# The first stage of a quantised decoder layer rewritten, with Wq rounded on ScalarE and VectorE alone

## The chip, the cores and the metric

The kernel is one program on the eight cores of one Trainium2 chip. Each core has its own engines: TensorE multiplies matrices, VectorE, ScalarE and GpSimd work on tiles of 128 partitions, SyncE issues transfers, and all of them run their own instruction stream, held together by semaphores. The metric is device time in microseconds (us) of the slowest core; lower is better.

## The reference

Four batches of 512 rows by 1,024 columns go through self-attention, cross attention and a layer of experts. Each adds to x. What the change touches is the self-attention, whose weights are rounded to -1, 0 and 1, and whose activations are rounded to eight bits:

```python
def _act_quant(x):
    scale = QB / jnp.clip(jnp.max(jnp.abs(x), axis=-1, keepdims=True), 1e-05, None)
    q = jnp.clip(jnp.round(x * scale), -QB - 1, QB) / scale
def _weight_quant(w):
    scale = 1.0 / jnp.clip(jnp.mean(jnp.abs(w)), 1e-05, None)
    q = jnp.clip(jnp.round(w * scale), -1.0, 1.0) / scale
def _bitlinear(x, w):
    return jnp.einsum('...i,oi->...o', _act_quant(x), _weight_quant(w))
...
normed = _layernorm(hidden_states, ln_w, ln_b)
q = _bitlinear(normed, Wq)   # 1,024 columns, 32 heads of 32
k = _bitlinear(normed, Wk)   # 256 columns, 8 groups
v = _bitlinear(normed, Wv)
q = _rope(q); k = _rope(k)
scores = jnp.einsum('bgrqd,bgkd->bgrqk', qg, k) * scale
attn = jax.nn.softmax(scores, axis=-1)
out = jnp.einsum('bgrqk,bgkd->bgrqd', attn, v)
return _bitlinear(out, Wo)
...
x = x + _L0_attn_ref(_layernorm(x, axis=-1), L0_attn_ln_w, L0_attn_ln_b, L0_attn_Wq, L0_attn_Wk, L0_attn_Wv, L0_attn_Wo)
x = x + _L0_xattn_ref(_layernorm(x, axis=-1), ctx_4096, ctx_4096, ...)
x = x + _L0_ffn_ref(_layernorm(x, axis=-1), ...)
```

The scale of a weight is one number over the whole matrix, so nothing of a weight can be rounded before all of it has been summed.

## The kernel before, in words

Two cores share a batch: each has 256 query rows of its own and works out keys and values for all 512 rows of its batch, as four tiles (`t`) of 128 rows. The program has three stages, each a block of its own with a barrier behind it: `project` (0 to 92.35 us of the profiled execution), `attend` (93.4 to 207) and `finish` (207.9 to 295.1). Within a stage each engine has a list of instructions in an order written out by hand, with waits on semaphores; nothing is reordered.

`project` makes the heads of self-attention. SyncE issues all loads in one queue, in the order in which they are used: x, ln_w and ln_b (each broadcast to 128 partitions, 512 KB), the rows of Wk in their natural order (`nat_k`), the transposed Wv and Wk (`raw_v`, `raw_k`), the eight pieces of Wq (`raw_q`), the eight rows of Wo (`nat_o`). The layer normalisation is shared: VectorE takes mean and variance (`stats`, `ln_factors`), ScalarE normalises (`normalise`), GpSimd multiplies by ln_w (`scale_ln`), VectorE adds ln_b and takes the largest value of a row (`token_scale`), ScalarE rounds to integers by adding a large constant MAGIC (`to_integers`), VectorE subtracts it (`quantise`), TensorE transposes, ScalarE copies the result out of PSUM (`lay_act`).

A weight's scale needs the mean of its absolute values. Because float sums in the reference are taken in a certain spacing, the rows of Wk and Wo are first rounded to a step (`spacing`, `round_row`, line 521), which a guessed mean from one first sum sets (`GUESS_K`, `GUESS_O`); the sum proper is then taken by ScalarE, and TensorE adds over partitions (`total`). With the scale known (`scale_of`), a weight w becomes w*wr + MAGIC (divide), is clipped to MAGIC-1 and MAGIC+1 (clip), and MAGIC is subtracted (limit). Wv and Wk are divided and limited by GpSimd and clipped by VectorE. Of Wq's eight pieces ScalarE divides six and VectorE two, VectorE clips eight, GpSimd limits seven, and VectorE the last one. `turn` is the rotary embedding (three operations on VectorE, then an addition on GpSimd); each head is then kept as a high and a low half in fp16 (`keys_high`, `keys_low`, `queries_high`, `queries_low`).

`attend` goes through 64 steps, a pair of heads and one tile of keys in each: maxima on VectorE (line 1048), Exp on ScalarE (`exps`, line 972), the low half of the result on VectorE (line 1052) or GpSimd, the products on TensorE. Beside them run 14 pieces of weights for later: they come into a ring of three buffers (`raw`) in the order of `STREAM`, and are split into two halves or, for Wo, rounded. `finish` is the cross attention and the experts.

## Time and profile before

| what | us |
|---|---|
| median of three runs | 298.87 |
| lowest and highest of them | 298.62, 309.93 |
| the profiled execution | 296.99 |
| its span on the slowest core (of 291.0 to 295.1) | 295.1 |
| busy in the span: TensorE, VectorE, ScalarE, GpSimd | 211.1, 232.2, 164.5, 133.8 |

The span is the time from the first to the last instruction of one core; the profiled execution is one of many, and its time lies 1.88 under the median. A time in a row of the trace counts from the start of the span. "DVE" is VectorE, "ACT" ScalarE, "POOL" GpSimd, "PE" TensorE, "SP" SyncE; a "q" behind a name is the engine's queue of issues. Names that begin with `p_` belong to `project`, with `a_` to `attend`, with `b_` to `finish`; a line number is that of the kernel before.

### The profile page before, as it was taken

The page shows a single profiled execution, that of the slowest core. Times are in us where ns is not written, and L with a number is a line of the kernel's source. Part 1 is how long each engine was busy: PE and PEld are TensorE (multiplying, and loading weights), DVE is VectorE, ACT ScalarE, POOL GpSimd, SP SyncE. Part 2 cuts the span into 40 slices and gives each one's busy share as a digit, 9 for nine tenths or more (in the row PEclk, how much of TensorE's full clock was granted, in tenths as well). Part 3 has the DMA queues.
Part 4 walks back from the last instruction along what each step waited for, and adds up shares of the span by engine and source line. Part 5 has one row for each costly group of instructions (what it writes and reads, how often), then busy time and mean ns, then how long its engine had stood idle before and what let it go on. Part 6 is the DMA issues. An engine that isn't in the chain of part 4 may idle for free. (4 is left out here: it accounts for less than half of the span.)

```text
span 295.1 us, 5052 instructions; the slowest of 8 cores (291.0 to 295.1 us)
## 1 busy us (share of the span) xinstructions
PE 211.1 (72%) x1947; PEld 129.0 (44%) x1947; DVE 232.2 (79%) x476; ACT 164.5 (56%) x240; POOL 133.8 (45%) x100
## 2 busy tenths in 40 slices
PE   0000224985498587988988796789898989988885
PEld 0000113331135233555655565344587866654461
DVE  0799988799994678999999989748686366786674
ACT  0046666679373369979989595130797544331330
POOL 0064555139575334996879788000007997000000
PEclk9999999999969779879999999599999999999999
DMA  6799999100000981242332400000499100000003
GB/s 135 232 370 279 300 304 320 77 1 2 0 0 6 282 296 62 74 142 74 91 127 74 143 10 1 2 0 2 123 315 343 76 2 2 0 1 2 0 0 144
DMA packets 12664, 32.58 MB, mean 110 GB/s; under 512 B 5216, under 2 KB 5344, under 8 KB 12000
## 3 DMA queue, kind: packets, MB, share of 16 engines
q1 hardware_dynamic: 12640, 32.25, 34.9%
q8 instruction: 16, 0.26, 0.3%
q14 instruction: 8, 0.07, 0.1%
HBM read 31.18 MB, written 1.05 MB: 109 GB/s over the span
## 5 line engine op out<-in xcount | busy, mean ns | idle before, releaser
L1029 POOL TENSOR_TENSOR a_lo<-a_pt 128x512 f16<-128x512 f32 x41 | 51.6, 1276 | 23.6 <-ACT a_pt L972 23.5
L972 ACT ACTIVATE a_pt<-a_psS,cst 128x512 f32<-128x512 f32 x64 | 41.8, 682 | 9.9 <-PE a_psS L864 9.6
L1048 DVE TENSOR_REDUCE a_nm<-a_psM 128x1 f16<-128x512 f32 x60 | 39.2, 683 | 4.3 <-PE a_psM L836 4.2
L836 PE MATMUL a_psM<-a_st 96*128 96x512 f16 x60 | 24.2, 414 | 7.3 <-DVE a_nm L1048 7.3
L877 PE MATMUL a_psO<-heads,a_pt 128*128 128x33 f16 x256 | 26.0, 181 | 4.0 <-DVE xt L1060 3.9
L864 PE MATMUL a_psS<-a_st 97*128 97x512 f16 x64 | 25.8, 403 | 3.1 <-ACT a_pt L972 2.0
L1499 POOL TENSOR_SCALAR b_raw<-b_raw 128x1024 f32<-128x1024 f32 x8 | 8.5, 1066 | 38.7 <-ACT Wo L1463 38.7
L877 PEld LDWEIGHTS a_psO<-heads,a_pt 128*128 128x128 bf16 x256 | 22.1, 98 | 8.8 <-DVE a_lo L1052 3.6
L879 PE MATMUL a_psO<-heads,a_lo 128*128 128x33 f16 x256 | 25.6, 179 | 0.0
L878 PE MATMUL a_psO<-heads,a_pt 128*128 128x32 f16 x256 | 25.6, 179 | 0.0
L1052 DVE TENSOR_TENSOR a_lo<-a_pt 128x512 f16<-128x512 f32 x23 | 25.2, 1104 | 0.0
L878 PEld LDWEIGHTS a_psO<-heads,a_pt 128*128 128x128 bf16 x256 | 21.2, 99 | 4.9 <-issue 0.6
L276 PE MATMUL p_psW<-p_wguess,p_ones 128*128 128x1 f32 x4 | 1.1, 355 | 30.5 <-ACT p_junk L374 29.2
L879 PEld LDWEIGHTS a_psO<-heads,a_lo 128*128 128x128 f16 x256 | 20.9, 97 | 0.0
L1282 PE MATMUL b_psQ<-b_zT_hi,wq_hi 128*128 128x256 f16 x64 | 17.5, 273 | 0.0
L1282 PE MATMUL b_psQ<-b_zT_hi,wq_lo 128*128 128x256 f16 x64 | 17.4, 273 | 0.0
L1282 PE MATMUL b_psQ<-b_zT_lo,wq_hi 128*128 128x256 f16 x64 | 17.4, 273 | 0.0
L955 ACT ACTIVATE a_st<-a_psT 96x1024 f16<-96x1024 f16 (+1 forms) x16 | 12.8, 801 | 8.2 <-PE a_psT L827 8.2
L1501 POOL TENSOR_TENSOR heads<-b_raw,Wo 128x1024 f16<-128x1024 f32 x8 | 17.0, 2130 | 0.7
L126 PE MATMUL p_psP<-p_Wt 128*128 128x512 f16 x54 | 14.7, 436 | 1.9 <-DVE p_turn_s L555 1.9
L1282 PE MATMUL b_psW<-Wo,b_oT_hi 128*128 128x512 f16 x32 | 12.1, 378 | 3.6 <-DVE b_oT_lo L1516 2.2
L276 PEld LDWEIGHTS p_psW<-p_wguess,p_ones 128*128 128x128 f32 x4 | 1.0, 311 | 30.7 <-issue 29.1
(252 smaller groups left out, 635.7 us busy)
## 6 DMA issues: line engine op xcount, KB each, us to landing
p_raw_q<-wqT SPq DMA_DIRECT2D x8, 512.0 KB, 16.4
a_raw<-woT SPq DMA_DIRECT2D x8, 512.0 KB, 3.5
...
```

The lines of the kernel that those rows point to most:

```text
L126: pe.matmul(bank[:], lhs, rhs, start=True, stop=True)
L836: pe.matmul(bank[:], st[0:96, g % ST_RING, 1 + pr, t * P:(t + 1) * P], st[0:96, g % ST_RING, 0, :], start=True, stop=True).then_inc(m_full, 1)
L864: pe.matmul(psS[step % 2][:], st[0:97, g % ST_RING, 0, c * P:(c + 1) * P], st[0:97, g % ST_RING, 1 + pr, :], start=True, stop=True).then_i ...
L877: pe.matmul(bank[:, t, :], pt_hi[h % 3][:, c, q], Vs[:, c, g, 0:DH + 1], start=(c == 0), stop=False)
L878: pe.matmul(bank[:, t, 0:DH], pt_hi[h % 3][:, c, q], Vs[:, c, g, DH + 1:], start=False, stop=False)
L879: mm = pe.matmul(bank[:, t, :], lo[:, h % 3, c, q], Vs[:, c, g, 0:DH + 1], start=False, stop=(c == NT - 1))
L972: act.activation(pt[:, h % 3, c, :], psS[step % 2][:], ACT.Exp, scale=cst[:, 0:1]).then_inc(s_free, 1)
L1029: ins = pool.tensor_tensor(lo[:, h % 3, c, :], pt[:, h % 3, c, :], pt_hi[h % 3][:, c, :], ALU.subtract)
L1048: dve.tensor_reduce(nm[:, g % 2, t, pr:pr + 1], bank_of(w)[0][:], AX.X, ALU.max, negate=True).then_inc(m_free, 1)
L1052: ins = dve.tensor_tensor(lo[:, h % 3, c, :], pt[:, h % 3, c, :], pt_hi[h % 3][:, c, :], ALU.subtract)
L1282: mm = pe.matmul(bank, l, r, start=(first and i == 0), stop=(last and i == len(terms) - 1))
L1501: pool.tensor_tensor(wout[1][:, k, :], raw[:, k, :], wout[0][:, k, :], ALU.subtract).then_inc(split_lo, 1)
```

## The change

The first stage is written anew, and some of its work goes to the second.

- ln_w and ln_b come as two small tables of 128 by 8 (`lnc`), which TensorE transposes and broadcasts into four banks of PSUM (`psA`). The whole normalisation is on VectorE: `weigh_centred` is (x - mean)*ln_w, `add_bias` is y*rs + ln_b, each one instruction with an operand in PSUM. `ln_factors` works once for all four tiles.
- Rounding the activations goes from ScalarE to GpSimd; `quantise` goes away, TensorE transposes the unrounded fp32 values with MAGIC still in them, and ScalarE's copies out of PSUM subtract it.
- ScalarE sums Wq in four pairs of pieces. Wq is rounded in eight units of two half pieces: ScalarE divides, VectorE clips and subtracts. GpSimd has none of it. The four turns of the keys, on VectorE ahead of Wq's scale before, stand between the units 3 to 6.
- Wq's total comes after the K and V products on TensorE, and 10 and 8 warming products stand ahead of the K and V and of the Q products.
- Wo's eight roundings and eight sums go to `attend`: four roundings ahead of the first maxima, three sums ahead of `lay_max(0)`, the rest in the steps 0 to 9, the total and the scale at step 12. Wo's natural rows are kept in buffers that live on. The stream brings wq and ra first and woT last, over 60 steps instead of 64.
- The scale of the scores is folded into the factors of q and k, so Exp has no scale operand. Half of wq for the cross attention has buffers of its own (`late`).

```diff
-            sp.dma_start(lnw[:], a["ln_w"].partition_broadcast(P)).then_inc(ln_in, 16)
-            sp.dma_start(lnb[:], a["ln_b"].partition_broadcast(P)).then_inc(ln_in, 16)
+            sp.dma_start(lnc[:, 0, :], a["ln_w"]).then_inc(ln_in, 16)
+            sp.dma_start(lnc[:, 1, :], a["ln_b"]).then_inc(ln_in, 16)
...
+            keep_warm(pe, WARM_KEYS, psX, ones[:].bitcast(F16)[:, 0:P], Wt[:, 0, 0:S])
...
+            pe.wait_ge(summed_q, KC // 2)
+            total(TOTAL_Q, [wpart[:, i:i + 1] for i in range(KC // 2)])
+            keep_warm(pe, WARM_QUERIES, psX, Wt[:, 0, 0:P], Wt[:, 0, 0:S])
...
+            for u in range(UNITS_Q):
+                scale_unit(u)
+                if u in (1, 2, 4, 6):
+                    values_high((1, 2, 4, 6).index(u))
...
+            def to_integers(t):
+                pool.wait_ge(tok_scale, t // 2 + 1)
+                pool.tensor_scalar(y[t], y[t], sq[:, t:t + 1], MAGIC, ALU.mult, ALU.add).then_inc(q_magic, 1)
...
-            for k in range(KC - 1):
-                limit(WQ, k, raw_q[:, k, :], Wt[:, k, 2 * KV:])
-            keys_low()
             for i in range(HALF_TURNS):
                 if i < HALF_TURNS - 1:
                     turn_queries(i)
+                if i == 0:
+                    keys_low()
...
+            def weigh_centred(t):
+                dve.scalar_tensor_tensor(y[t], xt[:, t, :], mv[:, t, 0:1], lnw_rows, ALU.subtract, ALU.mult)
...
+            def add_bias(t):
+                ins = dve.scalar_tensor_tensor(y[t], y[t], rs[:, t:t + 1], lnb_rows, ALU.mult, ALU.add)
...
+            def clip_unit(u):
+                dve.wait_ge(rounded_act, u + 1)
+                clip(WQ, unit_in(u))
+                dve.wait_ge(clipped[WQ], u + 1)
+                dve.tensor_scalar(unit_out(u), unit_in(u), MAGIC, None, ALU.subtract).then_inc(limited[WQ], 1)
...
+            for u in range(UNITS_Q):
+                clip_unit(u)
+                if u >= 3 and u < 7:
+                    turn_keys(u - 3)
...
-STREAM = (("woT", KC * D), ("wq", KC * D - LATE), ("ra", KC * (NE + E)))
+STREAM = (("wq", KC * D - LATE), ("ra", KC * (NE + E)), ("woT", KC * D))
+STREAM_STEPS = STEPS - 4
+ROUNDS_EARLY, SUMS_EARLY, SUM_STEPS, TOTAL_AT = 4, 3, (1, 3, 5, 7, 9), 12
...
-                act.activation(pt[:, h % 3, c, :], psS[step % 2][:], ACT.Exp, scale=cst[:, 0:1]).then_inc(s_free, 1)
+                act.activation(pt[:, h % 3, c, :], psS[step % 2][:], ACT.Exp).then_inc(s_free, 1)
...
             lay_stack(1, 0)
+            for j in range(SUMS_EARLY):
+                sum_wo(j)
             lay_max(0)
...
+            for j in range(ROUNDS_EARLY):
+                round_wo(j)
             for w in range(PER_G):
                 maxima(w)
...
+                if step < ROWS_O - ROUNDS_EARLY:
+                    round_wo(ROUNDS_EARLY + step)
+                if step == TOTAL_AT:
+                    dve.wait_ge(wo_total, 1)
+                    weight_scale(dve, ch, wm, wr, WO, wo_sum, D * D).then_inc(wo_scaled, 1)
```

The order on VectorE around the rounding of Wq, before (`p_raw_q` is Wq, `p_Wt` the rounded weights, `p_nat_o` and `Wo` the natural rows of Wo):

```order
L521 TENSOR_SCALAR p_nat_o<-p_nat_o,p_step_o 128x1024 x2
L529 TENSOR_SCALAR p_raw_q<-p_raw_q 128x1024 x3
L621 TENSOR_SCALAR p_raw_q<-p_raw_q,wr 128x1024
L529 TENSOR_SCALAR p_raw_q<-p_raw_q 128x1024 x4
L621 TENSOR_SCALAR p_raw_q<-p_raw_q,wr 128x1024
L529 TENSOR_SCALAR p_raw_q<-p_raw_q 128x1024
L627 TENSOR_SCALAR p_Wt<-p_raw_q 128x1024
L521 TENSOR_SCALAR Wo<-Wo,p_step_o 128x1024 x2
```

The same place now, at one unit of Wq with the turn of a tile of keys behind it (`p_psA` holds the K and V products):

```order
L550 TENSOR_SCALAR p_raw_q<-p_raw_q 128x2x512
L556 TENSOR_SCALAR p_Wt<-p_raw_q 128x2x512
L563 SCALAR_TENSOR_TENSOR p_turn_c<-p_psA,p_sx_k,p_cs 128x256
L564 SCALAR_TENSOR_TENSOR p_turn_s<-p_psA,p_sx_k,p_sn 128x8x16
L565 SCALAR_TENSOR_TENSOR p_turn_s<-p_psA,p_sx_k,p_sn 128x8x16
L570 SCALAR_TENSOR_TENSOR heads<-p_psA,p_sx,heads 128x8x32
```

Each unit has a clip and a subtraction on VectorE, Wo's roundings are gone from here, and the keys are turned between the units.

GpSimd's list for the first stage before, from its first multiplication by ln_w to the first additions of the turned queries:

```order
L437 TENSOR_TENSOR p_y<-p_y,p_lnw 128x1024 x2
L437 TENSOR_TENSOR p_turn_s<-p_turn_s,p_lnw 128x1024 x2
L440 TENSOR_SCALAR p_raw_v<-p_raw_v,wr 128x2048
L440 TENSOR_SCALAR p_raw_k<-p_raw_k,wr 128x2048
L445 TENSOR_SCALAR p_Wt<-p_raw_v 128x8x256
L445 TENSOR_SCALAR p_Wt<-p_raw_k 128x8x256
L450 TENSOR_TENSOR p_turn_c<-p_turn_c,p_turn_s 128x256 x4
L445 TENSOR_SCALAR p_Wt<-p_raw_q 128x1024 x7
L455 TENSOR_TENSOR heads<-p_turn_c,heads 128x32x32
L461 TENSOR_TENSOR p_turn_c<-p_turn_c,p_turn_s 128x512 x2
```

And GpSimd's list now (`p_y` and `p_turn_s` hold the activations):

```order
L450 TENSOR_SCALAR p_raw_v<-p_raw_v,wr 128x2048
L450 TENSOR_SCALAR p_raw_k<-p_raw_k,wr 128x2048
L446 TENSOR_SCALAR p_y<-p_y,p_sq 128x1024 x2
L454 TENSOR_SCALAR p_Wt<-p_raw_v 128x8x256
L454 TENSOR_SCALAR p_Wt<-p_raw_k 128x8x256
L446 TENSOR_SCALAR p_turn_s<-p_turn_s,p_sq 128x1024 x2
L459 TENSOR_TENSOR p_turn_c<-p_turn_c,p_turn_s 128x256 x4
L470 TENSOR_TENSOR p_turn_c<-p_turn_c,p_turn_s 128x512
L464 TENSOR_TENSOR heads<-p_turn_c,heads 128x32x32
```

The multiplications and the seven limits of Wq are gone, four roundings of activations have come between the steps of Wv and Wk, and the low half of the keys (the last row) comes after the first addition of queries instead of before it.

VectorE's list where the second stage begins, before (`a_nm` are the maxima):

```order
L1042 MEMSET a_magic 128x1
L1043 MEMSET a_st 1x4x512
L1048 TENSOR_REDUCE a_nm<-a_psM 128x1 x2
L1048 TENSOR_REDUCE a_nm<-a_psO 128x1 x2
L1048 TENSOR_REDUCE a_nm<-a_psS 128x1 x2
L1048 TENSOR_REDUCE a_nm<-a_psM 128x1 x4
L1079 TENSOR_SCALAR mb<-a_mk 128x128
```

And now:

```order
L1049 MEMSET a_magic 128x1
L1050 MEMSET a_st 1x4x512
L151 TENSOR_SCALAR Wo<-Wo,step_o 128x1024 x4
L1055 TENSOR_REDUCE a_nm<-a_psM 128x1 x2
L1055 TENSOR_REDUCE a_nm<-a_psO 128x1 x2
L1055 TENSOR_REDUCE a_nm<-a_psS 128x1 x2
L1055 TENSOR_REDUCE a_nm<-a_psM 128x1 x4
L1092 TENSOR_SCALAR mb<-a_mk 128x128
L1055 TENSOR_REDUCE a_nm<-a_psM 128x1 x2
L151 TENSOR_SCALAR wq_late_hi<-wq_late_hi,step_o 128x1024
```

Four roundings of Wo stand ahead of the first maxima, and one more after each group of maxima that follows.

## Rows read from the trace of the kernel before

**Rows 1.** Windows: PE, PEld, DVE, ACT, POOL busy (x), PEclk, DMA share, GB/s.

```profile
30.00:50.00 20.00, 5.26 (x37) 4.12 (x37) 17.43 (x32) 12.94 (x15) 11.90 (x5) 1.00 0.98 306
104.00:116.00 12.00, 9.48 (x51) 3.94 (x49) 10.01 (x17) 8.87 (x14) 3.51 (x4) 0.87 0.60 215
140.00:160.00 20.00, 17.68 (x286) 12.31 (x286) 19.83 (x37) 18.12 (x27) 16.67 (x15) 1.00 0.33 93
```

**Rows 2.** DMA issues: KB each, us from issue to landing.

```profile
p_nat_k<-wk_nat SPq DMA_DIRECT2D x1, 1024.0 KB, 14.1
```

**Rows 3.** Timeline (start, duration) of the first stage up to Wk's rounding.

```profile
5.65 0.67 SPq L257 DMA_DIRECT2D p_nat_k<-wk_nat  x1
...
14.61 1.28 ACT L336 ACT_TABLE_LOAD   x1 [14.61 <-DVE p_va L508]
...
27.04 1.90 ACT L374 ACTIVATE p_junk<-p_nat_k 128x2048 bf16<-128x2048 f32 x1
...
29.17 0.56 PE L276 MATMUL p_psW<-p_wguess,p_ones 128*128 128x1 f32 x2 [29.17 <-ACT p_junk L374]
...
32.20 1.53 DVE L521 TENSOR_SCALAR p_nat_k<-p_nat_k,p_step_k 128x1024 f32<-128x1024 f32 x2
```

**Rows 4.** Timeline of VectorE, a reduction from SBUF and a turn from PSUM.

```profile
35.76 1.22 DVE L536 TENSOR_REDUCE p_am<-p_turn_s 128x1 f32<-128x1024 f32 x1
...
79.78 0.73 DVE L553 SCALAR_TENSOR_TENSOR p_turn_c<-p_psP,p_sx,p_cs 128x512 f32<-128x512 f32 x1
```

**Rows 5.** Timeline of VectorE and GpSimd in the first stage.

```profile
11.39 0.17 DVE L505 TENSOR_SCALAR p_va<-p_mv 128x2 f32<-128x2 f32 x1
...
17.30 4.64 POOL L437 TENSOR_TENSOR p_y<-p_y,p_lnw 128x1024 f32<-128x1024 f32 x2 [16.84 <-ACT p_y L336]
...
17.57 2.09 DVE L505 TENSOR_SCALAR p_va<-p_mv 128x2 f32<-128x2 f32 x1
...
39.59 2.79 POOL L440 TENSOR_SCALAR p_raw_k<-p_raw_k,wr 128x2048 f32<-128x2048 f32 x1 [2.03 <-DVE wr L526]
...
63.68 0.68 DVE L529 TENSOR_SCALAR p_raw_q<-p_raw_q 128x1024 f32<-128x1024 f32 x1
```

**Rows 6.** Page part 5: a GpSimd group of the third stage.

```profile
L1499 POOL TENSOR_SCALAR b_raw<-b_raw 128x1024 f32<-128x1024 f32 x8 | 8.5, 1066 | 38.7 <-ACT Wo L1463 38.7
```

**Rows 7.** Timeline of TensorE and VectorE around the K and V products.

```profile
47.54 1.03 PE L283 MATMUL p_psT<-id,p_qi 128*128 128x128 f16 x8 [2.40 <-DVE p_qi L545]
...
50.34 9.77 PE L306 MATMUL p_psP<-p_Wt,p_aT 128*128 128x512 f16 x32
...
54.58 0.48 DVE L553 SCALAR_TENSOR_TENSOR p_turn_c<-p_psP,p_sx,p_cs 128x256 f32<-128x256 f32 x1
...
55.49 0.47 DVE L558 SCALAR_TENSOR_TENSOR heads<-p_psP,p_sx,heads 128x256 f16<-128x256 f32 x1
...
60.76 4.48 PE L126 MATMUL p_psP<-p_Wt 128*128 128x512 f16 x20
```

**Rows 8.** Groups of ScalarE in 93 to 200: count, busy, mean ns, idle before.

```profile
L972 ACT ACTIVATE a_pt<-a_psS,cst 128x512 f32<-128x512 f32 x64 | 41.8, 682 | 9.9 <-PE a_psS L864 9.6
...
L955 ACT ACTIVATE a_st<-a_psT 96x512 f16<-96x512 f16 x8 | 4.7, 584 | 0.5 <-PE a_psT L827 0.5
```

**Rows 9.** Timeline of the first stage's tail, GpSimd and VectorE.

```profile
75.32 2.55 POOL L455 TENSOR_TENSOR heads<-p_turn_c,heads 128x1024 f16<-128x1024 f32 x1
...
75.93 2.49 DVE L627 TENSOR_SCALAR p_Wt<-p_raw_q 128x1024 f16<-128x1024 f32 x1
...
91.67 0.68 DVE L647 TENSOR_TENSOR heads<-p_turn_c,heads 128x512 f16<-128x512 f32 x1
```

**Rows 10.** Timeline of the second stage's start, VectorE and GpSimd.

```profile
93.99 1.76 DVE L1043 MEMSET a_st<- 1x2048 f16 x1 [0.48 <-issue]
...
95.89 1.29 DVE L1048 TENSOR_REDUCE a_nm<-a_psM 128x1 f16<-128x512 f32 x2
...
98.12 0.13 POOL L1023 MEMSET vB_hi<- 64x8 f16 x1
```

More of the change, by code:

```diff
@@ L138, with spacing, round_row, weight_scale @@
 ROWS_K, ROWS_O = KV // P, D // P
+def spacing(dve, ch, steps, pos, mean, total, size):
+    ch.link(dve.tensor_scalar(mean, total, 1.0 / size, None, ALU.mult))
+    ch.link(dve.tensor_scalar(steps, pos, mean, None, ALU.mult))
+    ch.link(dve.tensor_scalar(steps.bitcast(I32), steps.bitcast(I32), EXPONENT, None, ALU.bitwise_and))
+    return dve.tensor_scalar(steps, steps, 1.5, None, ALU.mult)
+def round_row(eng, row, step):
+    return eng.tensor_scalar(row, row, step, step, ALU.add, ALU.subtract)
+def weight_scale(dve, ch, wm, wr, n, total, size):
+    ch.link(dve.tensor_scalar(wm[:, n:n + 1], total, 1.0 / size, EPS, ALU.mult, ALU.max))
+    return dve.reciprocal(wr[:, n:n + 1], wm[:, n:n + 1])
+def rows_of_wo(keep):
+    places = [keep["Wo"]] + keep["late"]
+    rows = [p[:].bitcast(F32).rearrange("p (j n) -> p j n", n=D) for p in places]
+    return [r[:, j, :] for r in rows for j in range(r.shape[1])]
 def project(nc, a, keep):
@@ L270, in _, with total @@
         def _(pe):
-            def total(use, chunks, ready=None):
+            def total(use, chunks):
+                if use == TOTAL_V:
+                    pe.wait_ge(total_read, 1)
+                elif use >= TOTAL_K:
+                    pe.wait_ge(scaled[(WV, WK, WQ)[use - TOTAL_K]], 1)
                 for i, src in enumerate(chunks):
-                    if ready is not None:
-                        pe.wait_ge(*ready[i])
-                    mm = pe.matmul(psW[use % 2][:], ones[:], src, start=(i == 0), stop=(i == len(chunks) - 1))
+                    mm = pe.matmul(psW[:, use:use + 1], ones[:], src, start=(i == 0), stop=(i == len(chunks) - 1))
@@ L329, in _ @@
-            total(TOTAL_O, [wsum[:, WO, j:j + 1] for j in range(ROWS_O)], [(summed[WO], j + 1) for j in range(ROWS_O)])
-            keep_warm(pe, WARM_PROJECT[1], psP[0], Wt[:, 0, 0:P], Wt[:, 0, 0:S])
+            keep_warm(pe, WARM_PROJECT, psT[0], Wt[:, 0, 0:P], Wt[:, 0, 0:S])
         @block.scalar
         def _(act):
-            def normalise(t):
-                act.wait_ge(ln_scale, t // 2 + 1)
-                act.activation(y[t], xt[:, t, :], ACT.Identity, scale=rs[:, t:t + 1], bias=va[:, t:t + 1]).then_inc(xhat, 1)
@@ L771, in pieces_at @@
         def pieces_at(step):
-            return range(max(len(pieces) * step // STEPS, 0), max(len(pieces) * (step + 1) // STEPS, 0))
+            first, last = (min(max(len(pieces) * at // STREAM_STEPS, 0), len(pieces)) for at in (step, step + 1))
+            return range(first, last)
         def wait_piece(eng, i):
@@ L922, in _ @@
                     weigh(h - 2, c)
+                if step == TOTAL_AT:
+                    pe.wait_ge(summed_o, ROWS_O)
+                    for j in range(ROWS_O):
+                        mm = pe.matmul(wo_sum, keep["ones"][:], wsum_o[:, 1 + j:2 + j], start=(j == 0), stop=(j == ROWS_O - 1))
+                    mm.then_inc(wo_total, 1)
                 if CTX_AT <= step < CTX_AT + CTX_STEPS:
@@ L1635, in build @@
             "id32": sb("id32", [P, P], F32),
+            "ones": sb("ones", [P, P], F32),
+            "late": [sb(f"wq_late_{p}", [P, LATE], F16) for p in ("hi", "lo")],
+            "wsum_o": sb("wsum_o", [P, 1 + ROWS_O], F32),
+            "pos_o": sb("pos_o_rows", [P, ROWS_O], F32),
+            "step_o": sb("step_o", [P, ROWS_O], F32),
+            "nat_o_in": [ctx.enter_context(nc.semaphore(f"nat_o_in{j}")) for j in range(ROWS_O)],
             "heads": heads,
```

471 lines of the change are left out of this document (219 added, 252 removed).

## The prediction

> **What bounds the kernel now.** I read the windows first, to see which engine sets the pace of each stage, then the timelines of the first stage in order, then the instruction groups of the second. In the first stage no engine is full: from 30 to 50 us VectorE is busy 17.43 of 20, ScalarE 12.94 and GpSimd 11.90, while the DMA engines are full at 306 GB/s [rows 1]. So its end is a chain: the guessed mean of Wk, the scales of Wv and Wk, their rounding on GpSimd, the K and V products, the sum of Wq, the rounding of Wq, the Q products, the turning of q and k. In the second stage VectorE is busy 19.83 of 20 us between 140 and 160 [rows 1]: work added to it there is paid in full unless it falls into the gaps near the stage's start.
>
> **First stage, part by part** (times from the profiled execution's start). *The way to the scales.* Two broadcasts of 512 KB each go, ahead of the natural rows of Wk in one queue. Those rows were issued at 5.65 and took 14.1 [rows 2, 3], so they are there by 19.75; 1,049 KB less at 306 GB/s is 3.4, so 16.3. ScalarE no longer normalises, so its first sum starts at once: a table load 1.28, then from the start of the sum (27.04) to the end of TensorE's total (29.73) 2.7 [rows 3], which makes 20.3. The spacing (four small operations of 0.17, with their waits 0.8) and two roundings (1.53 for two [rows 3]) give 22.6. Then two bias additions, two reductions. The fused addition with an operand in PSUM has no row at 1,024 columns: it costs between the 1.22 of the reduction over 1,024 columns and twice the 0.73 of the 512-column form that reads PSUM, 1.46 [rows 4]; I take 1.25, since that form has a fixed part which is paid once. Two of each are 5.0, small operations 0.9: Wv's scale at 28.5. Two weighings (2.5) and 0.4: Wk's scale at 31.4. What VectorE did before, statistics and two weighings, it should have done by about 19.3, hidden behind ScalarE's sum; if it is late, each microsecond is one on this chain.
>
> *GpSimd.* The four additions of ln_w leave it (4.64 for two [rows 5]); four roundings to integers come to it, between the steps of Wv and Wk. At 1,066 ns for 1,024 columns [rows 6] Wk's division ends at 31.4 + 2.1 = 33.5, the four conversions cost 4.3, the two subtractions 4.3. VectorE's two clips lie in the same stretch (0.68 for 1,024 columns, so 2.7 for both [rows 5]). Do the two engines wait for each other? A 128x2 operation of VectorE took 0.17 alone, and 2.09 when it met a GpSimd operation that ran from 17.30 [rows 5], so an operation of this kind can wait for one of GpSimd. I take the clips as serial: 33.5 + 11.3 = 44.8 for the last conversion; without any exclusion 42.1. (The Trainium skill, "SBUF — State Buffer", section "Who interferes with whom", says that VectorE's two-port operations and GpSimd exclude each other for a whole instruction, and that a form with one SBUF operand and the other in PSUM does not; by that rule the weighings and additions from PSUM are free of it, and the clips are not, which is the 44.8 as well.)
>
> *TensorE.* The last tile's sixteen transposes are in fp32 now. Eight in fp16 took 1.03 [rows 7]; twice that for fp32 and two copies near 0.58 [rows 8] with their hand-offs make 3.5 (1.6 at the least): 48.3. Ten warming and 32 real products: the 32 took 9.77, so 0.305 each, twenty warming ones 4.48, so 0.224 each [rows 7]; 42 are 9.4 to 12.8, I take 11.2: 59.5, with the first real product at about 50.6, where before it was 50.34 [rows 7]. The chain whose first total comes nine microseconds earlier (20.3 against 29.73) loses them again to the conversions that now stand on GpSimd in front of the transposes. Wq's total and scale, 1.5: 61.0. Bounds: 56.4 (42.1, 9.4 and quick hand-offs) and 66.0 (below).
>
> *Wq.* ScalarE scales eight units of 1,024 columns, 1.2 until the first (half of the 1.90 for 2,048 [rows 3], and a hand-off); VectorE clips and subtracts, 0.68 less overlap each, 1.30 per unit, so 10.4. Four turns of k stand between; one ran from 54.58 to 55.96 [rows 7], 1.38, so 5.5: they were before Wq's scale in the old order and are behind it now. Each can meet one of GpSimd's additions of the turned k; I allow 4×0.5. The last unit is ready 19.1 after the scale, at 80.1 (17.1 without the allowance). In the old order VectorE's last subtraction ended at 78.42 (2.49 from 75.93 [rows 9]), so leaving GpSimd out costs about what the earlier scale gave.
>
> *Tail.* From the last unit: a turn of q 1.45 (0.73 [rows 4] and two halves); keys_low, which the new order puts behind GpSimd's first addition, 2.55 for 1,024 columns [rows 9], and that addition over 512 half of it, 1.27; the third turn waits for both (5.3). Two turns (8.2), the last addition (9.2), two copies of ScalarE near 1.0 (11.1), the last subtraction 0.68 [rows 9], with hand-offs 12.0. So 92.1 against 92.35 (0.68 from 91.67 [rows 9]): a gain of 0.2, with corners of 6.9 gained (56.4 and no allowance) and 5.8 lost.
>
> **Second stage.** *Four roundings of Wo before the first maxima.* Two took 1.53 [rows 3], four 3.0. The maxima started at 95.89, when VectorE had ended its memset of 1.76 from 93.99 [rows 10], so VectorE itself was what they waited for, and all 3.0 are on the path. GpSimd's memsets ran until 98.25 [rows 10]; no row here shows whether they hold VectorE back: if so, the roundings start at 98.25, and the cost is 5.5. I take 4.0, a little nearer to the end without it, since the memset and maxima of VectorE ran under them. Three sums on ScalarE (about 1.0 each, half of 1.90 [rows 3]) end in the time that it idles before the first maxima are laid. *Four more in steps 0 to 3, five sums in steps 1 to 9.* From 104 to 116 VectorE was busy 10.01 of 12, ScalarE 8.87 [rows 1]. 3.06 less 2.0 of gaps is 1.1 at the least; ScalarE's five sums, 5.0 less 3.1 of its gaps, add 1.9 where they do not lie beside VectorE's work: 5.0 at the most. I take 3.0, VectorE's own work, because it runs without a gap later on and what is late there stays late. *Total and scale at step 12*: three small operations on a full VectorE, 0.5 (0 to 1). Sum 7.5, ends 4.1 and 11.5. The stream of weights has the same pieces and ends four steps earlier, and the third stage issues the same instructions on half of wq in other buffers: nothing, since the steps that follow cover the last pieces. If Wo, now last in the stream, comes late to its product, that costs one clip of 1,024 columns, 0.7 [rows 5].
>
> The profiled execution took 296.99 around a span of 295.1, the median is 298.87; I add the difference to the median: 298.87 − 0.2 + 7.5 = **306.2**.
>
> **Rivals.** *Not slower: the engines of the first stage do not get into each other's way* (chance 0.16). It decides at the last conversion: at 42 instead of 45 us, with warm products, Wq's scale is there at 56.4, and the units need 17.1. For it: the operands from PSUM. Against it: GpSimd's division of Wk took 2.79 beside a busy VectorE [rows 5], not twice 1.07 [rows 6]. 298.87 − 6.9 + 7.5 = 299.5. *Exp without its scale operand* (0.14): the scale is folded into q and k, so Exp reads no per-partition operand. Exp took 682 ns, a plain copy of 512 columns 584 [rows 8]; 64 × 0.098 = 6.3. For it: ScalarE is busy 18.12 of 20 [rows 1]. Against it: VectorE at 19.83 comes later. 306.2 − 6.3 = 299.9. (The Trainium skill, "ScalarE: Activation LUTs", section "What ACT_TABLE_LOAD costs", gives about 93 ns for each such operand; 64 of them would be 6.0, and the row of copies agrees.) *Both* (0.06): 293.0 and below with the second stage's lower end, 289.6; this alone is faster. *GpSimd slowed throughout* (0.11): its division of Wk took 2.79 in company, not 2.13 [rows 5, 6]; 8,192 columns at that rate cost 2.6 more, the additions at 1.46 0.8, cold products 1.6, in all 5.0, and 0.8 in the tail: 298.87 + 5.8 + 7.5 = 312.2.
>
> **Numbers.** The forecast has 0.53, and its own range 302.5 to 310.5. The range 297 to 311.5 leaves out the faster case, the slowest and some of the tails of the two middle ones. About 2% is what this measurement can tell from no change: slower above 304.85, faster under 292.9. Some 0.38 of the forecast and 0.11 give 0.49 slower, the rest with both middle rivals 0.45 the same, 0.06 faster.
>
> **What would show it.** Wq's scale near 61 and its last unit near 80; the first stage's end near 92; Exp shorter by a tenth of a microsecond, yet VectorE full; the maxima starting 3 to 5 us later after the stage's start, and the second stage some 7 longer. I am wrong if the scale comes before 57, if the conversions overlap with VectorE's work, or if the second stage grows by less than 4.

## The result and the profile after

The changed kernel takes **310.17 us** (median of 4 runs, 308.44 to 310.86) against 298.75 for the kernel before, a ratio of 1.0394 with a 95% interval of 1.0325 to 1.0462: 11.4 us slower. One of the four runs of the kernel before, 309.93, was in a slower state and is left out of the ratio. The sign is the forecast's; the time is 4.0 above the 306.2 that was forecast, near the upper end of its own range of 302.5 to 310.5.

The first view to read after a whole stage was rewritten is not a row but a division: where does each stage begin? On VectorE's timeline the second stage begins with a tiny memset of `a_magic`. For every core I noted that start and, counted from it, the first maxima, the first Exp, the Exp of steps 8, 16 and 48, and the start of the third stage. The table holds the medians of the eight cores, for all kernels of this study (us).

| kernel | second stage starts | first maxima | first Exp | step 8 | step 16 | step 48 | third stage |
|---|---|---|---|---|---|---|---|
| before | 91.3 | 2.4 | 9.8 | 23.0 | 32.3 | 72.4 | 114.5 |
| after | 89.0 | 6.7 | 15.1 | 32.2 | 43.3 | 86.6 | 128.3 |
| e1_warm | 88.6 | 6.7 | 14.3 | 30.8 | 42.3 | 85.2 | 128.0 |
| e2_keys_first | 82.1 | 6.7 | 15.1 | 32.2 | 43.2 | 86.5 | 127.9 |
| e3_wo_back | 88.7 | 2.4 | 9.8 | 22.4 | 33.4 | 75.6 | 117.4 |
| e4_exp_alone | 90.4 | 2.4 | 9.8 | 22.5 | 31.5 | 73.7 | 116.1 |
| e5_pool_subtracts | 86.1 | 6.7 | 15.1 | 32.2 | 46.1 | 87.5 | 128.8 |
| e6_stream_back | 89.4 | 2.4 | 9.8 | 22.6 | 32.9 | 76.3 | 117.1 |
| e7_both_ends | 82.9 | 2.4 | 9.8 | 22.8 | 34.1 | 76.4 | 118.5 |
| e8_rounds_in_gap | 88.8 | 3.6 | 10.6 | 29.0 | 43.9 | 86.5 | 128.2 |
| e9_64_steps | 84.9 | 2.4 | 9.8 | 22.9 | 31.8 | 72.0 | 114.9 |
| e10_exp_operand | 83.9 | 2.4 | 9.8 | 23.2 | 32.3 | 73.1 | 115.5 |
| e11_sums_stay | 87.4 | 3.2 | 12.5 | 28.3 | 39.6 | 82.7 | 124.5 |

After against before: the first stage ends 2.3 earlier, the second takes 13.8 longer, together 11.5, near the measured 11.4. The agreement is in part chance: the slowest cores of these two profiled executions are 13.9 apart. Within the second stage 9.3 of the 13.8 are lost by step 8.

The medians hide a spread. The cores of one execution run the same program, yet their second stages take 113.8 to 117.4 in the kernel before and 125.8 to 131.0 after, and step 16 comes at about 43 on five cores of the changed kernel and at 46.3 on three. A difference of 2 or 3 us between two rows is not clear of that.

**First stage.** The timeline of the changed kernel's slowest core (core 5: start, duration, then in brackets the idle time before and what ended it), to be set beside [rows 3, 5, 7, 9]:

```profile
20.29 1.91 ACT L396 ACTIVATE p_junk<-p_nat_k 128x2048 bf16<-128x2048 f32 x1
...
33.76 0.16 DVE L547 RECIPROCAL wr<-wm 128x1 f32<-128x1 f32 x1
...
34.09 1.97 POOL L450 TENSOR_SCALAR p_raw_k<-p_raw_k,wr 128x2048 f32<-128x2048 f32 x1 [0.65 <-DVE wr L547]
36.04 4.23 POOL L446 TENSOR_SCALAR p_y<-p_y,p_sq 128x1024 f32<-128x1024 f32 x2
...
43.99 2.21 POOL L446 TENSOR_SCALAR p_turn_s<-p_turn_s,p_sq 128x1024 f32<-128x1024 f32 x2
...
51.21 7.07 PE L340 MATMUL p_psA<-p_Wt,p_aT 128*128 128x512 f16 x32
...
59.39 0.17 DVE L547 RECIPROCAL wr<-wm 128x1 f32<-128x1 f32 x1
...
77.69 0.69 DVE L556 TENSOR_SCALAR p_Wt<-p_raw_q 128x1024 f16<-128x1024 f32 x1
...
83.29 0.75 DVE L563 SCALAR_TENSOR_TENSOR p_turn_c<-p_psX,p_sx_q,p_cs 128x512 f32<-128x512 f32 x1 [2.02 <-POOL heads L464]
```

The chain runs as the prediction has it: Wk's scale, GpSimd's roundings, K and V products, Wq's scale (59.4), the last unit (ends at 78.4), the third turn's wait for the keys' low half. One more row will matter below: VectorE stands idle for 14.07 us ahead of Wq's scale.

```profile
59.20 0.16 DVE L546 TENSOR_SCALAR wm<-p_psW 128x1 f32<-128x1 f32 x1 [14.07 <-PE p_psW L306]
```

**Second stage.** The same core, from its start to the first Exp, to be set beside [rows 10]:

```profile
91.29 1.76 DVE L1050 MEMSET a_st<- 1x2048 f16 x1 [0.48 <-issue]
93.08 4.44 DVE L151 TENSOR_SCALAR Wo<-Wo,step_o 128x1024 f32<-128x1024 f32 x4
96.93 0.66 POOL L1030 MEMSET vB_hi<- 64x8 f16 x1
97.45 1.28 DVE L1055 TENSOR_REDUCE a_nm<-a_psM 128x1 f16<-128x512 f32 x2
...
101.27 1.04 ACT L978 ACTIVATE a_junk<-Wo 128x1024 bf16<-128x1024 f32 x1
...
104.50 1.06 ACT L957 ACTIVATE a_st<-a_psT 1x512 f16<-1x512 f16 x2
105.86 0.60 ACT L967 ACTIVATE a_pt<-a_psS 128x512 f32<-128x512 f32 x1 [0.29 <-PE a_psS L853]
```

Four roundings stand between VectorE's memset and the first maxima, and three sums (3.2, from 101.27) between ScalarE's last stack and the laying of the maxima at 104.50, which the first scores need. The windows answer to [rows 1] (us, then busy PE, PEld, DVE, ACT, POOL with counts, granted clock, DMA share, GB/s):

```profile
30.00:50.00 20.00, 9.34 (x39) 7.42 (x40) 14.78 (x20) 9.68 (x15) 14.08 (x8) 0.52 0.94 300
104.00:116.00 12.00, 8.88 (x36) 3.64 (x37) 8.88 (x14) 8.12 (x15) 3.59 (x3) 0.64 0.43 168
140.00:160.00 20.00, 17.16 (x259) 12.21 (x259) 19.60 (x33) 14.93 (x25) 11.45 (x10) 0.91 0.28 81
```

Two things stand out. VectorE is about as full in 140 to 160 as before. And the granted clock has fallen in all three windows; over 90 to 140 it is 0.56 where the kernel before had 0.86 (a mean over stretches at 1.2 and at 2.4 GHz). The first fence is after, the second before:

```profile
90.00:140.00 50.00, 39.16 (x280) 21.98 (x280) 38.44 (x58) 31.89 (x53) 19.68 (x17) 0.56 0.41 118
```

```profile
90.00:140.00 50.00, 39.75 (x419) 22.93 (x418) 41.91 (x70) 34.58 (x50) 29.02 (x27) 0.86 0.45 138
```

So there are two theories for the second stage. One is the work that moved into it, Wo's roundings, sums, total and scale, paid where it stands. The rival is the clock: TensorE idles while that work is done, is granted half its speed, and the rest of the stage runs late.

### The profile page after: what moved, and what is told of

It is laid out like the page before. It is cut to its first block and busy times, and to the rows that moved or that the text cites. A ratio compares the mean times of both kernels' runs of the same rounds, so it can differ in the third digit from the quotient of the medians.

```text
span 309.0 us, 5035 instructions; the slowest of 8 cores (301.8 to 309.0 us)
## 1 busy us (share of the span) xinstructions
PE 227.5 (74%) x1957; PEld 141.5 (46%) x1957; DVE 225.1 (73%) x451; ACT 155.9 (50%) x236; POOL 115.4 (37%) x93
## 3 DMA queue, kind: packets, MB, share of 16 engines
q1 hardware_dynamic: 11296, 31.08, 32.9%
## 5 line engine op out<-in xcount | busy, mean ns | idle before, releaser
L1036 POOL TENSOR_TENSOR a_lo<-a_pt 128x512 f16<-128x512 f32 x41 | 49.6, 1226 | 39.5 <-ACT a_pt L967 39.4
L967 ACT ACTIVATE a_pt<-a_psS 128x512 f32<-128x512 f32 x64 | 37.2, 594 | 16.0 <-PE a_psS L853 15.4
L825 PE MATMUL a_psM<-a_st 96*128 96x512 f16 x60 | 29.4, 503 | 9.2 <-DVE a_nm L1055 8.5
L853 PE MATMUL a_psS<-a_st 97*128 97x512 f16 x64 | 29.3, 458 | 3.5 <-ACT a_st L957 1.9
L1059 DVE TENSOR_TENSOR a_lo<-a_pt 128x512 f16<-128x512 f32 x23 | 22.3, 972 | 0.0
L950 ACT ACTIVATE a_st<-a_psT 96x1024 f16<-96x1024 f16 (+1 forms) x16 | 12.9, 806 | 12.8 <-PE a_psT L816 12.5
L371 ACT ACTIVATE p_raw_q<-p_raw_q,p_magic,wr 128x1024 f32<-128x1024 f32 x8 | 9.6, 1235 | 9.0 <-DVE wr L547 9.0
L825 PEld LDWEIGHTS a_psM<-a_st 96*128 96x128 f16 x60 | 6.5, 109 | 16.7 <-issue 12.2
L459 POOL TENSOR_TENSOR p_turn_c<-p_turn_c,p_turn_s 128x256 f32<-128x256 f32 x4 | 2.9, 725 | 28.0 <-DVE p_turn_s L565 28.0
L1299 PE MATMUL b_psW<-Wo,b_oT_lo 128*128 128x512 f16 x32 | 12.1, 379 | 0.0
L1299 PE MATMUL b_psW<-heads,b_oT_hi 128*128 128x512 f16 x32 | 12.1, 379 | 0.0
```

What stands on the lines that cost most here:

```text
L825: pe.matmul(bank[:], st[0:96, g % ST_RING, 1 + pr, t * P:(t + 1) * P], st[0:96, g % ST_RING, 0, :], start=True, stop=True).then_inc(m_full, 1)
L853: pe.matmul(psS[step % 2][:], st[0:97, g % ST_RING, 0, c * P:(c + 1) * P], st[0:97, g % ST_RING, 1 + pr, :], start=True, stop=True).then_i ...
L950: act.activation(st[0:96, g % ST_RING, first:first + num, :].rearrange("p a q -> p (a q)"), psT[0:96, 0:num * S], ACT.Copy).then_inc(t_fre ...
L967: act.activation(pt[:, h % 3, c, :], psS[step % 2][:], ACT.Exp).then_inc(s_free, 1)
L1036: ins = pool.tensor_tensor(lo[:, h % 3, c, :], pt[:, h % 3, c, :], pt_hi[h % 3][:, c, :], ALU.subtract)
L1059: ins = dve.tensor_tensor(lo[:, h % 3, c, :], pt[:, h % 3, c, :], pt_hi[h % 3][:, c, :], ALU.subtract)
```

## The experiments

Each ratio is against the kernel before in the same session (298.27 for the first four, 297.95 for e5 to e8, 297.90 for e9 and e10, 297.77 for e11).

**e1: TensorE kept warm.** Warming products with no result are put at the joint of the stages and before the first scores.

```diff
-            keep_warm(pe, WARM_PROJECT, psT[0], Wt[:, 0, 0:P], Wt[:, 0, 0:S])
+            keep_warm(pe, WARM_PROJECT + 12, psT[0], Wt[:, 0, 0:P], Wt[:, 0, 0:S])
...
+                keep_warm(pe, num, psC, hot[:, 0:P], hot[:, 0:S])
```

> The changed kernel with more warming products of TensorE: 12 more at the end of the first stage, and 6, 6, 8 and 6 in the four places where TensorE waits ahead of the second stage's first scores. Nothing else is changed. Theory A (the part of the second stage's loss that VectorE's added work does not explain is TensorE at its lower clock, which followed its idling around the border of the stages): the granted clock from 90 to 140 us rises from 0.56 to 0.67 to above 0.75, and the time falls from 310.2 by 4 to 8 us, to 302 to 306. Theory B (the loss is VectorE's work alone, and a faster TensorE would only wait for it): within 1.5 us of 310.2, whatever the clock.

308.96, ratio 1.0372 (1.0310 to 1.0434): 1.2 below the changed kernel, which is within the spread of the runs. The granted clock of 90 to 140 on the slowest core rose to 0.76:

```profile
90.00:140.00 50.00, 42.03 (x343) 23.18 (x340) 40.74 (x60) 34.24 (x57) 21.46 (x19) 0.76 0.40 118
```

The first Exp came 0.8 earlier and step 8 1.4, but the stage ended only 0.3 earlier. So the low clock at the start of the stage is not what costs most of the 13.8. More than that e1 does not show, because it raised the clock mostly in the first 20 us of the stage: from 0.50 to 0.91 there on the slowest core, and from 0.59 to 0.61 in the next 20, where the kernel before has 0.83. The next 20 us in the three kernels, in the order after, e1, before:

```profile
110.70:130.70 20.00, 17.07 (x121) 9.26 (x120) 16.98 (x24) 16.80 (x29) 8.95 (x8) 0.59 0.13 35
109.60:129.60 20.00, 16.78 (x124) 9.97 (x123) 16.51 (x23) 15.96 (x27) 8.24 (x7) 0.61 0.17 53
113.40:133.40 20.00, 16.98 (x228) 10.58 (x229) 18.92 (x28) 17.59 (x26) 16.41 (x14) 0.83 0.26 80
```

The cores of one execution say more, since they differ in nothing of the program. These are whole second stages, two cores of the kernel before, two of the changed kernel and one of e1:

```profile
90.00:203.80 113.80, 92.42 (x1159) 56.16 (x1160) 99.45 (x176) 75.33 (x108) 65.61 (x55) 0.93 0.30 90
89.80:207.20 117.40, 96.60 (x1158) 58.76 (x1159) 99.49 (x175) 75.66 (x108) 64.68 (x55) 0.87 0.29 87
88.80:214.60 125.80, 101.71 (x1175) 61.77 (x1176) 108.05 (x187) 79.23 (x124) 65.39 (x55) 0.81 0.28 81
90.70:221.70 131.00, 107.64 (x1174) 65.40 (x1174) 108.31 (x186) 79.35 (x124) 64.78 (x55) 0.77 0.27 78
87.20:211.60 124.40, 102.85 (x1200) 60.84 (x1201) 108.15 (x186) 78.91 (x124) 66.69 (x55) 0.89 0.27 82
```

Within a kernel the core with the lower clock takes 3.6 or 5.2 longer, so the clock may well have a share (which of the two leads is not shown). But the core of e1 at 0.89 still needs 7.0 more than the core of the kernel before at 0.87, which the mean clock does not explain.

**e2: the turns of k before Wq's scale.** Three turns go into VectorE's idle 14 us, and ScalarE's four value copies ahead of the first unit.

```diff
+            for t in range(NT - 1):
+                turn_keys(t)
             scale_of(WQ, TOTAL_Q, D * D)
+            turn_keys(NT - 1)
...
-                if u >= 3 and u < 7:
-                    turn_keys(u - 3)
```

> The changed kernel with the four turns of the keys on VectorE, and ScalarE's four copies of the values, moved from between the units of Wq to the idle time ahead of Wq's scale (VectorE stood still from 45.1 to 59.2 us). The last turn stays behind the scale. Theory A (the turns between the units are paid in full, 4 x 1.38, and the wait for the keys' low half, 2.0, goes with them): the last unit is ready some 5.5 us earlier, near 73, the first stage ends near 84 instead of 90.4, and the time is 303 to 305. Theory B (TensorE is kept at a lower clock or another wait takes their place, so that the second stage gives it back): the first stage ends earlier, but the time is 308 or more.

303.74, ratio 1.0196 (1.0151 to 1.0240). The second stage starts 6.9 earlier and is itself unchanged (127.9), so the gain of the first stage arrives nearly whole (6.4 in the time). On core 3 the last unit is ready at 69.57; the wait for the keys' low half stays:

```profile
68.88 0.69 DVE L559 TENSOR_SCALAR p_Wt<-p_raw_q 128x1024 f16<-128x1024 f32 x1
...
74.50 0.75 DVE L566 SCALAR_TENSOR_TENSOR p_turn_c<-p_psX,p_sx_q,p_cs 128x512 f32<-128x512 f32 x1 [2.03 <-POOL heads L466]
```

**e3: all of Wo's work back in the first stage**, into the same idle stretch: guess, spacing, eight roundings and eight sums before Wq's units, total and scale at the stage's end.

```diff
+            dve.tensor_reduce(wsum_o[:, 0:1], nat_o[0], AX.X, ALU.add, apply_absolute_value=True).then_inc(guessed_o, 1)
...
+            for j in range(ROWS_O):
+                dve.wait_ge(nat_o_in[j], 16)
+                round_row(dve, nat_o[j], step_o[:, j:j + 1]).then_inc(nat_o_round, 1)
...
-            for j in range(ROUNDS_EARLY):
-                round_wo(j)
...
-            for j in range(SUMS_EARLY):
-                sum_wo(j)
```

> The changed kernel with Wo's eight roundings and eight sums back in the first stage, in the idle time of VectorE and ScalarE ahead of Wq's scale, and its scale at that stage's end; the second stage has none of it. Theory B (VectorE's work alone): the first stage ends within 1 us of 90.4, the first maxima begin 4.4 us earlier, and the second stage is shorter by the 7.5 us that were reckoned, so 302 to 303.5. Theory A (the wait for the late maxima also kept TensorE idle and so at its lower clock): the clock from 90 to 140 us rises above 0.75, and the second stage is shorter by 10 to 14, so 296 to 300.

298.17, ratio 1.0004 (0.9976 to 1.0031): 12.0 us come back, and the first stage pays nothing for them (88.7 against 89.0). VectorE did the eight roundings while it would have waited:

```profile
47.09 2.98 DVE L151 TENSOR_SCALAR Wo<-Wo,step_o 128x1024 f32<-128x1024 f32 x4
...
51.44 1.53 DVE L151 TENSOR_SCALAR wq_late_lo<-wq_late_lo,step_o 128x1024 f32<-128x1024 f32 x2
56.89 0.16 DVE L554 TENSOR_SCALAR wm<-p_psW 128x1 f32<-128x1 f32 x1 [3.92 <-PE p_psW L309]
```

The work that moved is thus the cause of the loss. The figures on record for the clock theory hold here too (the clock of 90 to 140 is 0.83), because removing the work also removed the idle time of TensorE; how much of the 12.0 went by way of the clock, e3 cannot tell.

**e4: Exp without its scale operand, in the kernel before.** Wk's and Wq's scales are folded into the factors of k and q.

```diff
-                act.activation(pt[:, h % 3, c, :], psS[step % 2][:], ACT.Exp, scale=cst[:, 0:1]).then_inc(s_free, 1)
+                act.activation(pt[:, h % 3, c, :], psS[step % 2][:], ACT.Exp).then_inc(s_free, 1)
```

> The kernel before with one part of the change alone: the scale of the scores goes into the factors of k and q in the first stage, so that Exp has no scale operand. The rival that the prediction named (Exp is on the second stage's path): 64 x 0.09 to 0.10 us shorter, 292 to 293 us. What the prediction chose (VectorE is full and ScalarE's gain is lost in waiting): 298 to 299.5, with Exp near 594 instead of 682 ns.

298.84, ratio 1.0020 (0.9988 to 1.0052). Each Exp is 90 ns shorter than in [rows 8], 5.8 us in all, and the kernel no faster:

```profile
L976 ACT ACTIVATE a_pt<-a_psS 128x512 f32<-128x512 f32 x64 | 36.7, 592 | 15.3 <-PE a_psS L868 14.1
```

ScalarE waits for TensorE's scores for 15.3 instead of 9.9: nearly all of the time saved became idle time.

**e5: GpSimd takes Wq's subtractions**, as in the kernel before.

```diff
+            for u in range(UNITS_Q):
+                pool.wait_ge(clipped[WQ], u + 1)
+                pool.tensor_scalar(unit_out(u), unit_in(u), 1.0, -MAGIC, ALU.mult, ALU.add).then_inc(limited[WQ], 1)
+                if 3 < u:
+                    turn_keys(u - 4)
...
-                dve.tensor_scalar(unit_out(u), unit_in(u), MAGIC, None, ALU.subtract).then_inc(limited[WQ], 1)
```

> The changed kernel with GpSimd back in the rounding of Wq: VectorE clips each unit, GpSimd subtracts; GpSimd's additions of the turned keys stand behind its units 4 to 7. Theory A (a subtraction of 0.69 less on VectorE for each unit is a gain, since VectorE sets the pace there at 1.33 a unit): ScalarE or GpSimd then set it at 1.14 to 1.5 with the keys' turns beside them, the last unit is ready 3 to 5 us earlier, and the time is 305 to 307.5. Theory B (VectorE and GpSimd hold each other up by as much as is taken off VectorE, which would be the reason to leave GpSimd out): within 1.5 us of 310.2.

308.47, ratio 1.0349 (1.0298 to 1.0399), 1.7 better than after, but the two intervals overlap. The first stage gains 2.9. The second stage is 2.8 later at step 16 and 0.5 at its end; the 2.8 is no effect of the edit alone, since three cores of the changed kernel reach step 16 as late (46.3). The result lies between the two expectations. The clips of VectorE take 1.15 beside GpSimd's 1.04, where alone they took 0.69, and GpSimd starts when a clip has ended, so much of the second engine is lost:

```profile
66.73 1.15 DVE L553 TENSOR_SCALAR p_raw_q<-p_raw_q 128x1024 f32<-128x1024 f32 x1
67.97 1.04 POOL L489 TENSOR_SCALAR p_Wt<-p_raw_q 128x1024 f16<-128x1024 f32 x1 [0.64 <-DVE p_raw_q L553]
```

**e6: e3 with the weights streamed in the old order** (Wo's first).

```diff
-STREAM = (("wq", KC * D - LATE), ("ra", KC * (NE + E)), ("woT", KC * D))
+STREAM = (("woT", KC * D), ("wq", KC * D - LATE), ("ra", KC * (NE + E)))
```

> The kernel with Wo's rounding back in the first stage, and the order of the weights' stream as before the change too (woT, wq, ra instead of wq, ra, woT), over 60 steps as in the change. The second stage of the run with Wo back was still some 4 us longer than before the change, 2.8 of them between the steps 32 and 48, although VectorE had the same work. Theory A (the order of the stream costs that: VectorE's and GpSimd's steps for Wo fall together with their own work late in the stage): 3 to 4 us less than the 298.2 of that run, 294 to 295.5. Theory B (it is the clock, the spread between cores, or Exp's new shape): within 1.5 of 298.2.

298.63, ratio 1.0024 (0.9999 to 1.0049): as e3. No cost of the order shows.

**e7: e2 and e6 together**, with the keys' low half also moved ahead of the turns of q on GpSimd, and Wo's sums spread around ScalarE's other work.

```diff
                 turn_keys(t)
+            keys_low()
...
-                if i == 0:
-                    keys_low()
```

> The changed kernel with what the runs point to: Wo's rounding and the turns of the keys in the idle time ahead of Wq's scale, six of Wo's sums there and two behind Wq's units, the keys' low half ahead of GpSimd's first addition of queries, the stream in the order from before the change. If the parts add up: 298.2 less 6.5 for the turns, 2 for the wait for the low half and 3 to 4 for the stream, 286 to 288. If the first stage's idle time does not hold both the roundings and the turns, or the second stage gives the earlier start back in waiting: 291 to 295.

294.11, ratio 0.9878 (0.9827 to 0.9930). That is 1.2% below the kernel before, yet the parts do not add: the moved step runs on GpSimd beside VectorE's last unit, and each holds the other up (2.50 for a subtraction that takes 0.69, 2.67 for a step that took 2.12 in the changed kernel):

```profile
68.80 2.67 POOL L483 TENSOR_TENSOR heads<-p_turn_c,heads 128x1024 f16<-128x1024 f32 x1 [9.37 <-ACT heads L389]
...
69.52 2.50 DVE L575 TENSOR_SCALAR p_Wt<-p_raw_q 128x1024 f16<-128x1024 f32 x1
```

And the second stage, now without any of Wo's work, still takes 118.5 and not 114.5.

**e8: the early roundings behind the first eight maxima.**

```diff
-ROUNDS_EARLY, SUMS_EARLY, SUM_STEPS, TOTAL_AT = 4, 3, (1, 3, 5, 7, 9), 12
+ROUNDS_EARLY, SUMS_EARLY, SUM_STEPS, TOTAL_AT = 4, 0, (1, 2, 3, 5, 6, 7, 9, 10), 12
...
-            for j in range(ROUNDS_EARLY):
-                round_wo(j)
             for w in range(PER_G):
                 maxima(w)
+            for j in range(ROUNDS_EARLY):
+                round_wo(j)
```

> The changed kernel with the four early roundings of Wo behind the first eight maxima of the second stage, where VectorE waits anyway (4.4 us before its ninth maximum), instead of ahead of them, and with the three early sums of ScalarE in the steps 2, 6 and 10. VectorE and ScalarE do the same work in the stage. Theory A (the place: the roundings were on the path to the first scores): the first Exp comes 4 to 5 us earlier after the stage's start, and the time is 305 to 307. Theory B (the amount: VectorE is full later, so what is gained at the start is lost again by step 32): within 1.5 of 310.2.

308.08, ratio 1.0315 (1.0261 to 1.0368): between the two expectations, and its interval overlaps that of the changed kernel. The first Exp comes 4.5 earlier than after, step 8 still 3.2, step 16 is 0.6 later. The gap at the stage's start hid the early roundings; that the eight sums, now all in the steps, took the gain back is a reading, not a test. VectorE then waits for the total, whose sixteen instructions take 3.55 at the lower clock:

```profile
125.16 3.55 PE L916 MATMUL a_psC<-wsum_o,ones 128*128 128x1 f32 x16
128.74 0.16 DVE L155 TENSOR_SCALAR wm<-a_psC 128x1 f32<-128x1 f32 x1 [3.68 <-PE a_psC L916]
```

**e9: e7 with the stream spread over 64 steps again instead of 60.**

```diff
-STREAM_STEPS = STEPS - 4
+STREAM_STEPS = STEPS
...
+            for i in pieces_at(STEPS - 1):
+                split_low(i)
```

> The run that joined both ends (294.1), with the weights' stream over 64 steps again instead of 60, so that the second stage is that of the kernel before the change in all but Exp, which has no scale operand. That stage took 119 to 120 us there against 113.8 to 114.5 before. Theory A (the denser stream makes VectorE late late in the stage, and TensorE idles and falls to its lower clock, 0.69 to 0.75 there): the stage falls to about 115, the time to 289 to 291. Theory B (the shorter Exp itself, or the state in which the stage begins, is what differs): within 1.5 of 294.1.

**291.50, ratio 0.9786 (0.9731 to 0.9840): the shortest time of the study**, 6.4 us below the kernel before in the same session. The second stage is 114.9, 3.6 less than in e7; the first stage, which has no edit, ends 2.0 later here, so by the times the step is worth 2.6. From 68.9 to 78.9 us of the stage VectorE of the slowest core is busy 8.97 of 10 us at a granted clock of 1.00, in e7 (second fence) 8.01 at 0.66:

```profile
155.00:165.00 10.00, 8.36 (x136) 5.72 (x136) 8.97 (x14) 6.32 (x12) 7.46 (x6) 1.00 0.33 105
```

```profile
152.30:162.30 10.00, 9.45 (x116) 5.82 (x113) 8.01 (x16) 5.54 (x9) 5.25 (x5) 0.66 0.30 102
```

**e10: e9 with a scale operand on Exp** (an operand of ones), the opposite of e4.

```diff
-                act.activation(pt[:, h % 3, c, :], psS[step % 2][:], ACT.Exp).then_inc(s_free, 1)
+                act.activation(pt[:, h % 3, c, :], psS[step % 2][:], ACT.Exp, scale=cst[:, 0:1]).then_inc(s_free, 1)
```

> The run with the stream over 64 steps, and Exp with a scale operand again, which holds ones; the second stage's instructions are then those of the kernel before the change, one for one. Theory A (the stream was the cause): the same as the run with 64 steps, within 1. Theory B1 (Exp without an operand makes the stage longer): the stage falls to 114 and the time to 289 to 290.5 only here. Theory B2 (the stage inherits its length from the state at its start, TensorE's clock and the place of the loads): 118 to 120 us for the stage here too, and 293 to 295 in all.

291.62, ratio 0.9792 (0.9739 to 0.9844): the same as e9. No gain from leaving out Exp's operand shows in either kernel.

**e11: of Wo's work only the roundings go back to the first stage**; sums, total and scale stay in the second. The roundings still stand in the first stage's idle stretch.

```diff
-            for j in range(ROWS_O):
-                act.wait_ge(nat_o_round, j + 1)
...
+            for j in range(SUMS_EARLY):
+                sum_wo(j)
...
+                if step in SUM_STEPS:
+                    sum_wo(SUMS_EARLY + SUM_STEPS.index(step))
```

> The changed kernel with Wo's eight roundings alone in the first stage, in VectorE's idle time ahead of Wq's scale; ScalarE's eight sums, TensorE's total and the scale stay in the second stage where the change put them. The run with all of it back won 12.0 us. Theory A (the roundings on VectorE are what the second stage paid for, 4.4 ahead of the first maxima and four more behind): most of the 12 comes back, 300 to 302. Theory B (ScalarE, which had no gap from step 4 to 12 with the sums between its Exps, and the total at step 12, for which VectorE waited 1.7 us, are as dear as the roundings): only half comes back, 303 to 306, and the first Exp is early while the loss appears between the steps 0 and 16.

304.96, ratio 1.0235 (1.0195 to 1.0275): about half comes back. Between after, e11 and e3 the second stage goes 128.3, 124.5, 117.4, so the roundings cost 3.8 and the sums with total and scale 7.1, each with what it does to the clock. Core 3 shows how the three early sums get onto the path:

```profile
95.31 1.04 ACT L985 ACTIVATE a_junk<-Wo 128x1024 bf16<-128x1024 f32 x1
...
98.55 1.06 ACT L965 ACTIVATE a_st<-a_psT 1x512 f16<-1x512 f16 x2
...
100.79 1.29 DVE L1062 TENSOR_REDUCE a_nm<-a_psM 128x1 f16<-128x512 f32 x2 [5.36 <-PE a_psM L833]
...
123.54 0.16 DVE L155 TENSOR_SCALAR wm<-a_psC 128x1 f32<-128x1 f32 x1 [1.39 <-PE a_psC L924]
```

The transposes of the maxima, which the laying waits for, were over at 96.16; the sums hold it until 98.55, and behind that VectorE stands idle for 5.36 (3.35 on the same core in e3).

## Why the prediction was right in sign and short in size

**First stage, forecast −0.2, measured −2.3: right in mechanism.** Wk's sum waited for its data until 19.0, not 16.3, and with that the scales of Wv and Wk came 2.8 and 2.5 late; the last conversion ended at 46.2, against 44.8. From there to the first warming product it was 2.6, forecast 3.5, and the ten warming and 32 real products took 9.5 (the 32 alone 7.07), where 11.2 had been allowed; so Wq's scale came at 59.4 instead of 61.0. From the scale to the last unit it was 19.0, forecast 19.1: units without a turn of k came 1.34 apart, those with one 3.0, of which 0.36 is a clip stretched beside GpSimd's addition, the allowance of 0.5. The wait for the keys' low half was there with 2.02. Two of the rivals' conditions can be read: the scale did not come at 56.4 (*not slower*), and the conversions did overlap with the clips, but the engines were not free of each other: from the end of Wk's division to the last conversion it was 10.1, between the 8.6 of no exclusion and the 11.3 of the serial sum. GpSimd's conversions took 2.1 each beside VectorE's clips and 1.1 alone, so the engines do hinder each other. (The Trainium skill, "SBUF — State Buffer", section "Who interferes with whom", says so of VectorE's two-port forms; the 2.50 for 0.69 in e7 agrees.) But *GpSimd slowed throughout*, whose 312.2 is near the measured time, is not what happened: the stage ended earlier, not 5.8 later.

**Second stage, forecast +7.5 between 4.1 and 11.5, measured +13.8: the step that failed.** The terms for the sums and for the stream were too small and the one for the roundings too large. That the time fell into the range all the same is partly luck: the first stage gained 2.1 more than forecast, and without that the time would be near 312.3 (an estimate, 310.17 and 2.1). The runs take the sum apart; the parts are differences of medians, and the cores of one kernel differ by up to 5.2.

- *The roundings*, 4.0 early and 3.0 later in the forecast, cost 3.8 together. The early four took 4.44, as allowed, and by the first Exp 2.6 is left of it (15.1 against e11's 12.5).
- *"Three sums on ScalarE ... end in the time that it idles before the first maxima are laid": this failed.* They cost 2.7 by the first Exp (12.5 in e11, 9.8 in e3). Three sums with their reads take 3.2, and ScalarE's gap there is 2.7 in e3; in e11 it had shrunk to 0.9 (95.31 to 96.16), because the stack ahead of it came late from a TensorE at its lower level (two products in 1.06, in e3 0.60). With e3's gap the sums would have cost about 0.5, an estimate from these rows, so the clock has a share here. The gap was priced from the page's idle time, and the sums were not laid into the timeline.
- *Five later sums, total and scale*, 0.5 in the forecast. Another 3.2 is lost by step 8 (5.9 between e11 and e3), and 7.1 is reached at the end. I had counted that ScalarE's gaps of 3.1 in 104 to 116 would take most of the sums; in e8 eight sums (8.4 on core 3), four roundings (4.0) and the total lost 9.7 on e3 between the first Exp and step 16, so little of them is hidden. The total is a wait as well, which the 0.5 left out: VectorE stood 1.39 to 3.68 for it.
- *The stream of weights, which "ends four steps earlier", at nothing: this probably failed too.* e3 has all of Wo's work back and its second stage is still 2.9 longer than before; e6 shows no cost of the order, and e9 gives 2.6 to 3.6 back with the number of steps alone. The 2.9 is the least sure part: four cores of e4, which has 64 steps and all of Wo's work in its old place, also take 117.1 to 117.4.

3.8, 7.1 and 2.9 are the 13.8, as they must be: each is the step from one kernel to the next between after, e11, e3 and before.

**Exp without its operand**: the rival said 6.3 if ScalarE bounded the stage. Exp went from 682 to 594 ns in the changed kernel, and nothing came of it where it was tested (e4, e10). (The Trainium skill, "ScalarE: Activation LUTs", section "What ACT_TABLE_LOAD costs", gives about 93 ns for such an operand; 88 to 90 here.) The prediction's objection was that VectorE at 19.83 of 20 "comes later"; the rows show only that ScalarE then waited for TensorE's scores.

**Leaving GpSimd out of Wq**, the change's own name, costs 1.7 by e5, which is not clear of the spread. What made the kernel slower is that Wo's quantisation left a stage in which VectorE now stands idle for 14 us for one without room; what it left unused is that the turns of k stood behind Wq's scale (6.4 in e2).

What stays open: why 60 steps instead of 64 cost some 3 us (the windows show VectorE with gaps and a lower clock there, not which wait came first), and how much of the 13.8 is the lower clock that came with the work, since e1 raised it mostly for the first 20 us and no run that has the work there raises it behind them.
